# Rope and latent attention layers: six of eight projections of a batch issued in two halves, output statistics in later steps

### What is the reference?

```python
# rope attention, on the layer norm of x
q, k, v = split(x @ Wqkv)
q = q * cos + rotate_half(q) * sin
k = k * cos + rotate_half(k) * sin
out = softmax(q @ k.T * HD ** -0.5) @ v
x = x + out @ Wo

# latent attention, on the layer norm of x
k = (x @ w_dk + b_dk) @ w_uk + b_uk
v = (x @ w_dv + b_dv) @ w_uv + b_uv
q = rope(x)                     # no projection of its own
k = rope(k)
out = softmax(q @ k.T * HD ** -0.5) @ v
x = x + out @ w_o + b_o
```

### What does the change do?

`BEGIN` names, for six projections, the step at which the first half of their matmuls is issued; the second half follows two steps later, at the step in `USES`, and only then is the PSUM bank reported ready. k0 and q1 stay whole. For k and q a half is one of the two contraction chunks, for v and Wo one of the two token tiles. Rotations, normalisation and the inversion of totals move by one to four steps. VectorE's statistics of a batch's output leave `add_out` and run at steps 25 and 29, the copy of the results one step after each.

```diff
--- before.py
+++ after.py
@@ -2010,22 +2010,28 @@
     RAISE = 1.0 if project_q else Q_RAISE
     KQ_TOP = 8.0 if project_q else 4.0 / Q_RAISE
 
-    USES = [(0, "k0"), (2, "q0"), (6, "v0"), (10, "v1"), (14, "k1"), (16, "q1"), (20, "Wo0"), (22, "Wo1"), (26, "xT0"),
+    USES = [(0, "k0"), (4, "q0"), (8, "v0"), (12, "v1"), (16, "k1"), (18, "q1"), (22, "Wo0"), (26, "Wo1"), (28, "xT0"),
             (30, "xT1")]
+    BEGIN = {"q0": 2, "v0": 6, "v1": 10, "k1": 14, "Wo0": 20, "Wo1": 24}
     if not project_q:
         USES = [(u, name) for u, name in USES if name[0] != "q"]
+        BEGIN = {name: u for name, u in BEGIN.items() if name[0] != "q"}
     OF_BATCH = {"xT0": 2, "xT1": 2, "k0": 1, "q0": 1, "k1": 1, "q1": 1, "v0": 1, "v1": 1, "Wo0": -1,
                 "Wo1": -1}
     FIRST_USES = [("xT0", 0), ("xT1", 0)] + [(n, 0) for n in ("k0", "q0", "k1", "q1", "v0", "v1") if project_q or n[0] != "q"]
     FIRST_USES += [("xT0", 1), ("xT1", 1)]
     END_USES = [(n, NB - 1) for n in ("Wo0", "Wo1")]
-    ROTATE_AT = [2, 4, 16, 18]
-    NORMALISE_AT, PV_AT = 6, 1
-    INVERT_AT, SCALE_AT = (25, 9), (28, 12)
+    ROTATE_AT = [2, 6, 18, 20]
+    NORMALISE_AT, PV_AT = 8, 1
+    INVERT_AT, SCALE_AT, STATS_AT = (26, 9), (30, 12), (25, 29)
 
     def uses_at(b, u):
 
         return [(name, b + OF_BATCH[name]) for at, name in USES if at == u and 0 <= b + OF_BATCH[name] < NB]
+
+    def begun_at(b, u):
+
+        return [(name, b + OF_BATCH[name]) for name, at in BEGIN.items() if at == u and 0 <= b + OF_BATCH[name] < NB]
 
     turn = {use: n for n, use in enumerate(FIRST_USES + [x for b in range(NB) for u in range(STEPS) for x in uses_at(b, u)]
                                            + END_USES)}
@@ -2304,9 +2310,9 @@
 
         @block.tensor
         def _(pe):
-            def work(name, nb):
-
-                if turn[name, nb]:
+            def work(name, nb, halves=(0, 1)):
+
+                if turn[name, nb] and 0 in halves:
                     pe.wait_ge(m_taken, turn[name, nb])
                 kind, n = name[:-1], int(name[-1])
                 if kind == "xT":
@@ -2315,18 +2321,19 @@
                         last = pe.transpose(psM[:, t * P:(t + 1) * P], xn[:, t, n * P:(n + 1) * P], ident[:, :])
                 elif kind in "kq":
                     w = wk if kind == "k" else wq
-                    for c in range(2):
+                    for c in halves:
                         last = pe.matmul(psM[:, :], w[:, c, n * P:(n + 1) * P], xnT[:, c, :], start=(c == 0), stop=(c == 1))
                 else:
-                    if kind == "Wo":
+                    if kind == "Wo" and 0 in halves:
                         pe.wait_ge(heads_scaled, 2 * nb + 2)
                     src, w = (xnT, wv) if kind == "v" else (attnT, wo)
-                    for t in range(2):
+                    for t in halves:
                         for c in range(2):
                             tok = (2 * n + t) * P
                             last = pe.matmul(psM[:, t * D:(t + 1) * D], src[:, c, tok:tok + P], w[:, c, :],
                                              start=(c == 0), stop=(c == 1))
-                last.then_inc(m_ready, 1)
+                if 1 in halves:
+                    last.then_inc(m_ready, 1)
 
             def max_scores(n):
 
@@ -2395,8 +2402,10 @@
                             value_sums(b, u // 2 - 1)
                         elif b:
                             value_sums(b - 1, 15)
+                    for name, nb in begun_at(b, u):
+                        work(name, nb, (0,))
                     for name, nb in uses_at(b, u):
-                        work(name, nb)
+                        work(name, nb, (1,) if name in BEGIN else (0, 1))
             value_sums(NB - 1, 15)
             for name, nb in END_USES:
                 work(name, nb)
@@ -2583,12 +2592,20 @@
                 i = nb * 4 + 2 * j
                 xs = X[:, i:i + 2, :]
                 dve.tensor_tensor(xs, xs, psM[:, :].rearrange("p (t d) -> p t d", t=2), ALU.add).then_inc(m_taken, 1)
+
+            def statistics(nb, j):
+
+                i = nb * 4 + 2 * j
                 emptied(dve, f"Wo{j}", nb)
                 for t in range(2):
                     dve.bn_stats(st[:, t, :], X[:, i + t, :]).then_inc(bns_done, 1)
                 dve.wait_ge(bns_done, nb * 4 + (2 * j + 2))
                 for t in range(2):
                     dve.bn_aggr(mv[:, t, :], st[:, t, :]).then_inc(agg_done, 1)
+
+            def keep_statistics(nb, j):
+
+                i = nb * 4 + 2 * j
                 dve.wait_ge(agg_done, nb * 4 + (2 * j + 2))
                 dve.tensor_copy(MV[:, i:i + 2, :], mv[:, :, :])
 
@@ -2626,6 +2643,11 @@
                             add_out(nb, int(name[-1]))
                     if top_of(b, u) is not None:
                         maxima(top_of(b, u))
+                    for j in range(2):
+                        if b and u == STATS_AT[j]:
+                            statistics(b - 1, j)
+                        if b and u == STATS_AT[j] + 1:
+                            keep_statistics(b - 1, j)
                     if b and u == INVERT_AT[1]:
                         invert_totals(b - 1, 1)
                     if u == INVERT_AT[0]:
@@ -2637,6 +2659,8 @@
             invert_totals(NB - 1, 1)
             for name, nb in END_USES:
                 add_out(nb, int(name[-1]))
+                statistics(nb, int(name[-1]))
+                keep_statistics(nb, int(name[-1]))
 
         @block.gpsimd
         def _(pool):
```

### What did one profiled run look like?

How to read it: one execution, slowest core, us unless ns; L and a number is a source line. 1 busy time by engine, 2 the same in 40 slices (tenths; PEclk the granted TensorE clock), 3 DMA queues, 4 the chain that set the end, 5 groups by cost and what they waited for, 6 DMA issues and landing times. The chain is left out here.

```text
span 2838.4 us, 40103 instructions
## 1 busy us (share of the span) xinstructions
PE 2254.9 (79%) x13166; PEld 1118.1 (39%) x13166; DVE 1920.0 (68%) x4453; ACT 1515.6 (53%) x2394; POOL 953.8 (34%) x883
## 2 busy tenths in 40 slices
PE   4799999999765788888667688499768888874698
PEld 2334444443553222222155455366422222223465
DVE  5788888887455888888463444777478888864343
ACT  2377667777633477776552433355237666762122
POOL 0232233330044254554024300445326546513211
PEclk7799999999887799999888899599869999996899
DMA  7566656651155133333226200556323333324341
GB/s 244 174 193 183 179 177 184 194 181 48 51 166 179 48 102 93 92 96 96 62 76 217 69 1 1 210 205 223 140 70 99 97 86 95 98 68 158 103 147 72
DMA packets 220385, 352.90 MB, mean 124 GB/s; under 512 B 39781, under 2 KB 165768, under 8 KB 215444
## 3 DMA queue, kind: packets, MB, share of 16 engines
q1 hardware_dynamic: 204644, 300.92, 33.9%
q0 software_dynamic: 15536, 49.41, 5.1%
HBM read 181.71 MB, written 168.89 MB: 124 GB/s over the span
## 5 line engine op out<-in xcount | busy, mean ns | idle before, releaser
L1816 DVE CUSTOM_DVE_ANT_0 decay_junk<-decay_scores_q,decay_corr 128x512 bf16<-128x512 f32 x512 | 338.1, 684 | 112.9 <-PE decay_scores_q L1553 111.1
L1733 ACT ACTIVATE decay_probs<-decay_scores_k 128x512 f32<-128x512 f32 x512 | 294.4, 597 | 191.4 <-PE decay_scores_k L1572 156.0
L2476 ACT ACTIVATE latent_probs<-latent_scores,latent_escale 128x1024 f32<-128x1024 f32 x256 | 280.2, 1114 | 153.5 <-PE latent_scores L2354 152.9
L2476 ACT ACTIVATE rope_probs<-rope_scores,rope_escale 128x1024 f32<-128x1024 f32 x256 | 280.3, 1114 | 145.0 <-PE rope_scores L2354 144.6
L2552 DVE TENSOR_REDUCE latent_mx<-latent_scores 128x2 f32<-128x1024 f32 x256 | 307.6, 1217 | 73.9 <-PE latent_scores L2341 73.0
L2552 DVE TENSOR_REDUCE rope_mx<-rope_scores 128x2 f32<-128x1024 f32 x256 | 308.3, 1216 | 65.4 <-PE rope_scores L2341 62.7
L1553 PE MATMUL decay_scores_q<-decay_KS,decay_QS 96*128 96x512 bf16 x512 | 205.0, 401 | 36.4 <-DVE decay_mx L1816 23.2
L1569 PE MATMUL decay_scores_k<-decay_QS,decay_KS 99*128 99x384 bf16 (+3 forms) x512 | 157.2, 308 | 14.9 <-DMA decay_QS<-decay_mT 7.2
L2341 PE MATMUL latent_scores<-latent_KS,latent_QS 48*128 48x512 f16 x512 | 104.7, 407 | 55.6 <-ACT latent_probs L2476 39.7
L2367 PE MATMUL latent_out_heads<-latent_probs,latent_Vaug 128*32 128x512 f32 x1024 | 143.5, 633 | 6.5 <-ACT latent_Osb L2467 4.0
L2367 PE MATMUL rope_out_heads<-rope_probs,rope_Vaug 128*32 128x512 f32 x1024 | 137.2, 608 | 6.4 <-ACT rope_Osb L2467 4.0
(11 more groups left out here) (445 smaller groups left out, 4978.2 us busy)
## 6 DMA issues: line engine op xcount, KB each, us to landing
decay_KS<-decay_parts_dram SPq DMA_DIRECT2D x64, 384.0 KB, 5.9
decay_QS<-decay_parts_dram SPq DMA_DIRECT2D x64, 384.0 KB, 6.8
decay_parts_dram<-decay_parts SPq DMA_DIRECT2D x56, 384.0 KB, 3.1
experts3x_w<-in_w_dram SPq DMA_DIRECT2D x16, 1024.0 KB, 12.0
weight_parts<-experts3x_w SPq DMA_DIRECT2D x8, 2048.0 KB, 7.7
experts4x_w<-weight_parts SPq DMA_DIRECT2D x8, 2048.0 KB, 8.0
decay_parts_dram<-decay_parts SPq DMA_DIRECT2D x56, 256.0 KB, 3.3
experts_xin<-dispatched SPq DMA_DIRECT2D x96, 128.0 KB, 3.0
```

The lines of the kernel that those rows point to most:

```text
L1733: act.activation(probs[:, (b * 16 + kk) % PSLOTS, h, :], psB[:, s % 2, :], ACT.Exp, scale=scale).then_inc(exp_done, 1)
L1816: dve.tensor_tensor_reduce(junk[:, a % 2, :], psA[:, A_BANK[k], :], corr[:, qt, :], 1.0, -3.0e38, ALU.mult, ALU.max, mx[:, grp % 2, qt, h: ...
L2476: act.activation(probs[:, kk % 2, 2 * (u % 2):2 * (u % 2) + 2, :], psS[:, slot_of("exp", n), :, :], ACT.Exp, scale=escale[:, 0:1]).then_in ...
```

### How fast was the old version?

| what | value |
|---|---|
| time, median of 3 (lowest to highest) | 2843.08 us (2830.63 to 2843.67) |
| profiled execution, its own time | 2840.21 us |
| its span | 2838.4 us |
| TensorE busy, over the span | 2254.9 us (79%) |
| VectorE busy | 1920.0 us (68%) |
| ScalarE busy | 1515.6 us (53%) |
| GpSimd busy | 953.8 us (34%) |
| rope exponentials, first to last start | 956.3 to 1403.4 us |
| rope, 1124 to 1180: TensorE, VectorE, ScalarE, GpSimd busy | 50.01, 47.00, 39.36, 29.43 of 56 us |
| latent, 2213 to 2269: the same | 46.84, 46.33, 39.76, 33.46 of 56 us |

### What was predicted before the run?

The prediction took the path of projections, GpSimd's rotary chains and DMA loads to bound a batch's first half, so of some 60 us it kept 0.5 to 1 us a batch, about 11 us over 14 batches: 2832 us, range 2806 to 2851.

### Did it help?

New time over old: 1.008, so slower.

The kernel with the change took 2861.78 us (median of 10 runs, 2854.82 to 2866.26), beside 2838.83 us for the kernel before in the same comparison: a ratio of 1.008, 95% interval [1.0062, 1.0097]. It is slower by some 23 us. The profiled execution took 2865.1 us.

The account below looks back on a forecast made before the run.

Parts of the forecast that it names:

- What a half is worth: Two layers: halves fill TensorE's 0.83 us waits for ScalarE's exponential; about 0.8 us per split projection, some 60 us taken alone.
- The first half of a batch gives nothing because its path keeps its length: Projection, rotary and DMA path to step 16 stays 29.5 us; TensorE comes about 4 us sooner and waits, gaining nearly nothing.
- the sum: Over 14 batches, 0.5 to 1 us kept from each, about 11 us faster in all.
- The second half shrinks by 0.5 to 1 us a batch: Second half of a batch, now about 27 us, can shrink; rotations two steps later push its load to about 26 us.
- The lower clock: Slower case, chance 0.15: second load lands after its need and longer idling lowers TensorE's clock; then about 2856 us.
- VectorE nearly full in the second half: In a batch's second half VectorE is nearly full, where rotations start two steps later; no size given.

### Why was the prediction wrong?

**The main cause.** The kernel lost 23 us because the time that the halves save in the first half of a batch is spent in one wait, and behind that wait TensorE ran at its lower clock. In each of the 14 batches that make projections for a next one, TensorE now reaches step 16 early and waits 2.4 to 5.5 us for the first half of the next `KS` and `QS` (0.2 to 2.1 us before, where it waited at all). Behind the wait the granted clock fell to 0.50, that is 1.2 for 2.4 GHz, for some 3 to 7 us. From that wait to the next batch this cost TensorE 2.1 us a batch in rope and 2.7 in latent, 33 us over the 14 batches, for 14 us before, all of it in latent. With unused matmuls in the wait the clock there stayed at 1.00 and the kernel took 2824.5 us, 37 us less.

The change also put the second half of k1 into the slow stretch, where it took 2.07 us for 1.13. The rotations of the second half start from it, and the first rotary operation on GpSimd began 7.0 to 8.4 us behind the waiting score, where it had been 2.9 us. With k1 whole and ahead of the wait it began 2.9 to 3.1 us behind and the kernel took 2829.3 us, 32 us less, although the clock still fell in 12 of 14 batches. The late start itself shows as waits at step 0 of 0.2 us a batch in rope and 0.6 in latent; so more of the 32 us is work taken out of the slow stretch than transfers that come earlier. Either edit alone gives back more than the whole loss, and both together 44 us, so they overlap.

**What a half is worth: nearly right.** It was put at 0.8 us for each split projection, some 60 us in all, if nothing else bound. With GpSimd's rotary work cut to 64 of 512 columns, so that the transfers come early, the change took the kernel from 2820.1 to 2768.9 us: 51 us. The moved statistics are part of that, so it isn't the price of the halves alone.

**The first half of a batch gives nothing because its path keeps its length: the first step that failed.** The path runs from the first projection through two rotary chains and the DMAs, and it was said to keep its length because the first projection and the first rotation stay. TensorE did arrive about 4 us early and wait (4.0 us in rope, 3.9 in latent on average). But the second rotation of the same path moves from step 4 to step 6. In the rope batch shown its chain waited 0.53 us for VectorE and ended 18.8 us after step 0, for 18.2 before. From step 0 to the score of step 16 a batch took 31.0 us in rope and 30.9 in latent, for 30.1 in both before. These 0.9 us a batch, 12.6 us in all, stood in the sum at nothing. No run put this rotation back, so rows show this cause and no experiment.

**The second half shrinks by 0.5 to 1 us a batch: the second step that failed.** From the waiting score to the next step 0 it grew instead, from 27.1 to 27.6 us in rope and from 27.4 to 28.2 in latent, 9 us in all. The sum had nothing for the lower clock behind the longer wait, which cost 2.1 us a batch in rope (0 before) and 2.7 in latent (1.9 before). With the clock held up by unused matmuls the second half took 25.9 and 25.7 us: it does shrink, and by more than was forecast. Its load, put at about 26 us, landed 27.0 to 28.2 us behind the score in rope. The lower clock was named only as the way in which the change could end slower, with 2856 us, if the load also came after its need. The clock fell in all 14 batches and the load came late in six (0.3 to 1.7 us); 2861.8 us came out. So the mechanism was seen but held unlikely (slower at all had a chance of 0.15), though in latent the clock had already fallen behind a wait of 2.1 us before the change.

The Trainium skill, on the page "TensorE: Matmul & The Clock Gate", section "HAM oscillation — how this bites in real kernels", describes a matmul loop in which each wait for a DMA is followed by a stretch at half rate, and advises to rearrange the loop. This trace agrees, with 0.50 granted behind the wait. Here filling the wait worked too (37 us).

**VectorE nearly full in the second half: right, and larger than thought.** With VectorE's statistics put back right behind the addition of Wo the changed kernel took 2892.6 us. Moving them later is worth 31 us there, which the prediction had given no price. So the halves and the new steps without this part cost 54 us (2892.6 - 2838.8).

**What stays open.** The two layers account for about 17.5 of the 25 us between the two profiled executions. The rest lies between and behind them, in code that the change doesn't touch; repeated runs of the kernel before lay up to 17 us apart, and it wasn't followed further. Not tried were the second rotation at its old step, and the moved statistics alone in the kernel before.

### What carries over to other kernels?

Spreading an engine's bursts pays only as far as its next wait for data lets it; look first for the transfer that the saved time will run into, here one that already ended 0.7 us late. Check every operation of that path for a new step, not only the first: here the second of two rotations moved and made the path 0.9 us longer. A longer wait of TensorE can be paid again behind it at half clock, so put work that can go there ahead of the wait, or fill the wait. And the price of an engine that is full (VectorE) has to be taken from the stretch in which it is full.

### What did the runs show of the hardware?

All 14 waits of TensorE at step 16 with the change, 2.4 to 5.5 us long, were followed by matmuls at half speed. With k1 whole, behind a wait of 2.85 us a whole projection took 3.31 us for 1.98. The length of the wait alone does not decide it: in that run the clock fell behind a wait of 2.65 us and stayed at 1.00 behind one of 2.79 us. The waits of up to 0.8 us in rope before the change left the granted clock at 1.00; behind one of 2.1 us in latent the value sums took 1.63 us for 1.06, so that some of this loss stood in the kernel before already. The fall need not show in the first matmul behind the wait: one score pair still took 0.39 us at 1280.47, and the matmuls after it 1.71 us for 1.13. Useless matmuls in the wait, 3.19 us of them, kept the clock at 1.00 and made the kernel faster by 1.3%.
